# The last layer's radial features made inside the third layer's edge loop

**Profile.** How to read it: one execution, slowest core, us unless ns; L and a number is a source line. 1 busy time by engine, 2 the same in 40 slices (tenths; PEclk the granted TensorE clock), 3 DMA queues, 4 the chain that set the end, 5 groups by cost and what they waited for, 6 DMA issues and landing times. The chain is left out here.

```text
span 8929.5 us, 158572 instructions
## 1 busy us (share of the span) xinstructions
PE 7045.3 (79%) x41668; PEld 5973.5 (67%) x41668; DVE 5955.9 (67%) x24801; ACT 4550.2 (51%) x14545; POOL 5509.9 (62%) x6658
## 2 busy tenths in 40 slices
PE   0303888888889889999989997788777777777777
PEld 0203777777777776777767776688666666666765
DVE  4403777777788875555666665566688888888873
ACT  0002666666666654555556665588644444444432
POOL 6877888888865535777567774244455555555540
PEclk9999999999999987999999997555588888888885
DMA  5332333333322211222222221122222222222220
GB/s 212 77 64 51 55 53 54 53 53 54 53 45 41 41 26 44 55 55 55 38 55 60 60 60 32 42 49 49 53 48 49 49 49 49 48 49 49 49 35 10
DMA packets 685141, 473.97 MB, mean 53 GB/s; under 512 B 312707, under 2 KB 641592, under 8 KB 684003
## 3 DMA queue, kind: packets, MB, share of 16 engines
q0 software_dynamic: 256000, 249.17, 15.5%
q1 hardware_dynamic: 418178, 188.98, 9.1%
q10 hardware_dynamic: 10078, 25.68, 0.8%
HBM read 364.19 MB, written 97.24 MB: 52 GB/s over the span
## 5 line engine op out<-in xcount | busy, mean ns | idle before, releaser
L1269 POOL DMA_INDIRECT l_edges_message<-target_table,l_edges_rows x880 | 1411.4, 1604 | 268.0 <-issue 267.7
L816 PE MATMUL l_edges_sums<-l_edges_prod,l_edges_hot 128*125 128x192 f32 (+1 forms) x7040 | 1172.8, 320 | 8.0 <-DVE l_edges_prod L875 7.7
L1516 ACT ACTIVATE l_edges_logits_turned<-l_edges_head_logits 12x256 bf16<-12x256 f32 (+1 forms) x440 | 164.2, 373 | 1830.6 <-PE l_edges_head_logits L1371 1830.6
L816 PEld LDWEIGHTS l_edges_sums<-l_edges_prod,l_edges_hot 128*125 128x125 f32 x7040 | 1087.9, 188 | 10.1 <-issue 9.6
L1259 POOL DMA_INDIRECT l_edges_message<-message_table,l_edges_rows x880 | 873.7, 993 | 349.0 <-issue 331.7
L729 POOL DMA_INDIRECT l_edges_message<-message_table,l_edges_rows x880 | 870.4, 989 | 253.3 <-issue 214.6
L1536 ACT ACTIVATE l_edges_vectors_by_y<-l_edges_message,l_edges_rows 128x96 f32<-128x96 f32 x2640 | 742.7, 360 | 462.1 <-DMA l_edges_message<-target_table,l_edges_rows 462.1
L778 ACT ACTIVATE l_edges_hot<-l_edges_hot,l_edges_rows 128x125 f32<-128x125 f32 x3080 | 936.8, 390 | 4.9 <-POOL l_edges_hot L741 4.9
L1358 PE MATMUL l_edges_dense<-l_edges_dense_v,l_edges_tensor_turned 128*128 128x128 f32 x5280 | 923.4, 321 | 0.0
L1358 PEld LDWEIGHTS l_edges_dense<-l_edges_dense_v,l_edges_tensor_turned 128*128 128x128 f32 x5280 | 837.2, 229 | 64.3 <-issue 61.7
L1334 PE MATMUL l_edges_turned<-k_consts,l_edges_tensor_product 128*128 128x128 f32 x5280 | 731.9, 284 | 110.9 <-ACT l_edges_tensor_turned L1486 95.0
(11 more groups left out here) (370 smaller groups left out, 18113.0 us busy)
## 6 DMA issues: line engine op xcount, KB each, us to landing
l_edges_rows<-rows_by_dst SPq DMA_DIRECT2D x660, 90.0 KB, 2.2
l_edges_message<-message_table,l_edges_rows POOLq DMA_INDIRECT x1760, 2.6
rows_by_dst<-front_pad_d SPq DMA_DIRECT2D x20, 990.0 KB, 17.8
l_radial_rows<-rows_by_dst SPq DMA_DIRECT2D x220, 90.0 KB
place_row_buffer<-in_edge_rows_dram SPq DMA_DIRECT2D x50, 328.1 KB
rows_by_src<-front_pad_s ACTq DMA_DIRECT2D x20, 759.0 KB, 12.5
l_edges_rows<-rows_by_src SPq DMA_DIRECT2D x220, 69.0 KB
l_edges_message<-target_table,l_edges_rows POOLq DMA_INDIRECT x880, 3.7
```

The costliest lines, as they stand in the source:

```text
L816: last = pe.matmul(out[0:PB, bank, col:col + n], hot[b][:, u, y, :], m, start=u == 0, stop=u == 1, skip_group_check=True)
L1269: pool.indirect_dma_start(out=msg[s][:, u, :], out_offset=None, in_=k.table_dst, in_offset=bass.IndirectOffsetOnAxis(ap=rows[s][:, u, R_DS ...
```

**Timings so far.**

| What | us |
|---|---|
| median of 3 runs | 8935.36 (8932.18 to 8943.38) |
| profiled execution | 8931.55 |
| its span | 8929.5 |
| TensorE busy | 7045.3 |
| VectorE busy | 5955.9 |
| ScalarE busy | 4550.2 |
| GpSimd busy | 5509.9 |

**Computes.**

```python
h = silu(_ln(edge_scalars @ rw1 + rb1, rg1, rbe1))      # last layer (L3): 64 values an edge
h = silu(_ln(h @ rw2 + rb2, rg2, rbe2))
w = h @ rw3 + roff
...
hid = silu(edge_scalars @ fc_w1 / sqrt(64))              # third layer (L2), the same edge_scalars
w = hid @ fc_w2 / sqrt(64)
w1, w2, w3, w4, w5 = split(w, [64, 128, 160, 192])
es, ev = h_s[edge_src], h_v[edge_src]
...                                                      # products of w, es, ev with edge_attr
agg_s = segment_sum(mid_s, edge_dst, n) / sqrt(16)
agg_v = segment_sum(mid_v, edge_dst, n) / sqrt(16)
```

**Modification.**

`radial_hidden` is removed. Its stages become methods of a class `Radial`, and the L2 loop calls them group by group, on the rows and the transposed scalars that it already has. Both norm stages share one PSUM bank for the products and one for the flipped tiles, the L2 sums have one PSUM buffer where they had two, and VectorE adds the sums at the head of its iteration. In iteration i SyncE issues the store of group i - 11, then the load of group i.

```diff
+class Radial:
+
+
+    MUL, VAR, NORM, FLIP, SILU, OUT = (1, 6), (2, 7), (3, 8), (4, 9), (5, 10), 11
+
+    def __init__(self, k, feat):
+        self.k, self.feat = k, feat
+        self.cen = [[k.sb(f"centred{n}{s}", [128, 2, 64]) for s in range(RING)] for n in range(2)]
+        self.sq = [k.sb(f"squares{n}", [128, 2, 64]) for n in range(2)]
+        self.var = [[k.sb(f"variance{n}{s}", [128, 2]) for s in range(2)] for n in range(2)]
+        self.tan = [[k.sb(f"radial_tanh{n}{s}", [64, GE]) for s in range(2)] for n in range(2)]
...
+        self.p_mul = k.ps("radial_product", [128, 2, 256])
+        self.p_flip = k.ps("radial_flipped", [128, 2, GE])
...
+    def beside(self, n, g):
+
+        return min(g + 5, NG - 1) if n else g - 5
+
+    def bank(self, pe, emptied, n, g, each):
+
+        if past(g, 1):
+            pe.wait_ge(emptied[n], g * each)
+        if n == 0 and g > 5:
+            pe.wait_ge(emptied[1], (g - 5) * each)
+
+    def store(self, sp, at):
+        g, s, r = at
+        sp.wait_ge(self.silued[1], g + 1)
+        sp.dma_start(self.k.hidden[ds(g * 64, 64), :], self.hid[1][s][0:64, :]).then_inc(self.out_done[s], 16)
+
...
+    def power(self, pool, n, at):
+        g, s, r = at
+        pool.wait_ge(self.vard[n], 2 * g + 2)
+        v = self.var[n][s % 2][:]
+        pool.tensor_tensor(v, v, self.k.half[:, 0:2], ALU.pow).then_inc(self.powed[n], 1)
+
+    def multiply(self, pe, n, at):
+        g, s, r = at
+        if n == 0:
+            src = self.feat[s % 2]
+        else:
+            pe.wait_ge(self.silued[0], g + 1)
+            src = self.hid[0][s]
+        self.bank(pe, self.cent, n, g, 1)
+        for u in range(2):
+            last = pe.matmul(self.p_mul[:, n, u * 64:u * 64 + 64], src[:, u * 128:u * 128 + 128],
+                             self.k.wt(f"l3_rw{n + 1}"), start=True, stop=True, skip_group_check=True)
+        last.then_inc(self.mul[n], 1)
+
+    def flip(self, pe, n, at):
+        g, s, r = at
+        pe.wait_ge(self.normed[n], g + 1)
+        self.bank(pe, self.affined, n, g, 2)
+        for u in range(2):
+            last = pe.transpose(self.p_flip[0:64, n, u * 128:u * 128 + 128], self.cen[n][s][:, u, :],
+                                self.k.const("ident"))
+        last.then_inc(self.flipped[n], 1)
+
+    def affine(self, act, n, at):
+        g, s, r = at
+        b = s % 2
+        for m, count in ((n, g + 1), (1 - n, self.beside(n, g) + 1)):
+            if count > 0:
+                act.wait_ge(self.flipped[m], count)
+        if past(g, 2):
+            act.wait_ge(self.silued[n], g - 1)
+        src = self.p_flip[0:64, n, :]
+        act.activation(self.tan[n][b][:], src, ACT.Tanh, scale=self.gb[:, 2 * n:2 * n + 1],
+                       bias=self.gb[:, 2 * n + 1:2 * n + 2]).then_inc(self.affined[n], 1)
+        act.activation(self.z[n][b][:], src, ACT.Identity, scale=self.k.wt(f"l3_rg{n + 1}"),
+                       bias=self.k.wt(f"l3_rb{n + 1}")).then_inc(self.affined[n], 1)
+
+    def centre(self, act, n, at):
+        g, s, r = at
+        for m, count in ((n, g + 1), (1 - n, self.beside(n, g) + 1)):
+            if count > 0:
+                act.wait_ge(self.mul[m], count)
+        if past(g, RING):
+            act.wait_ge(self.flipped[n], g - RING + 1)
+        act.activation(self.cen[n][s][:], self.p_mul[:, n, 0:128].rearrange("p (u f) -> p u f", u=2),
+                       ACT.Copy).then_inc(self.cent[n], 1)
+
...
+    def square(self, dve, n, at):
+        g, s, r = at
+        dve.wait_ge(self.cent[n], g + 1)
+        if past(g, 1):
+            dve.wait_ge(self.vard[n], 2 * g)
+        dve.tensor_tensor(self.sq[n][:], self.cen[n][s][:], self.cen[n][s][:], ALU.mult)\
+            .then_inc(self.squared[n], 1)
+
+    def reduce(self, dve, n, at):
+        g, s, r = at
+        dve.wait_ge(self.squared[n], g + 1)
+        if past(g, 2):
+            dve.wait_ge(self.normed[n], g - 1)
+        dve.tensor_reduce(self.var[n][s % 2][:], self.sq[n][:], AX_X, ALU.add).then_inc(self.vard[n], 1)
+
+    def scale(self, dve, n, at):
+        g, s, r = at
+        v = self.var[n][s % 2][:]
+        dve.wait_ge(self.vard[n], 2 * g + 1)
+        dve.tensor_scalar(v, v, 1 / 64, EPS, ALU.mult, ALU.add).then_inc(self.vard[n], 1)
+
+    def norm(self, dve, n, at):
+        g, s, r = at
+        dve.wait_ge(self.powed[n], g + 1)
+        dve.tensor_tensor(self.cen[n][s][:], self.cen[n][s][:],
+                          self.var[n][s % 2][:].unsqueeze(2).to_broadcast([128, 2, 64]), ALU.mult)\
+            .then_inc(self.normed[n], 1)
+
+    def silu(self, dve, n, at):
+        g, s, r = at
+        b = s % 2
+        dve.wait_ge(self.affined[n], 2 * g + 2)
+        if past(g, RING):
+            if n == 1:
+                dve.wait_ge(self.out_done[s], r * 16)
+            else:
+                dve.wait_ge(self.mul[1], g - RING + 1)
+        dve.scalar_tensor_tensor(self.hid[n][s][0:64, :], self.tan[n][b][:], 1.0, self.z[n][b][:],
+                                 ALU.add, ALU.mult).then_inc(self.silued[n], 1)
+
+
-def late_edges(k, tag, rows_dram, width, block_of, gather_col, local_col, y_cols, silu, acc):
+def late_edges(k, tag, rows_dram, width, block_of, gather_col, local_col, y_cols, silu, acc, beside=False):
...
-        feat = [k.sb(f"features{s}", [64, GE]) for s in range(2)]
+        feat = [k.sb(f"features{s}", [65 if beside else 64, GE]) for s in range(2)]
...
-        pa = [k.ps(f"sums{s}", [128, 2, 512]) for s in range(2)]
+        NP = 1 if beside else 2
+        pa = [k.ps(f"sums{s}", [128, 2, 512]) for s in range(NP)]
+        radial = Radial(k, feat) if beside else None
+
+        def radials(eng, j, c, *stages):
+            for stage, lags in stages:
+                for n in range(2):
+                    at = group(j, c, lags[n])
+                    if at and beside:
+                        stage(eng, n, at)
...
         @block.sync
         def _(sp):
             def body(j, c):
-                g, s, r = group(j, c, 0)
+                at = group(j, c, Radial.OUT)
+                if at and beside:
+                    radial.store(sp, at)
+                at = group(j, c, 0)
+                if not at:
+                    return
+                g, s, r = at
                 if past(g, RING):
                     sp.wait_ge(hots, g - RING + 1)
                     sp.wait_ge(turned, g - RING + 1)
                     sp.wait_ge(gathered[s], r * 32)
                 sp.dma_start(rows[s][:], view[ds(g, 1)].rearrange("a p u w -> p (a u) w"))\
                     .then_inc(row_in[s], 16)
-            steps(sp, body, 0)
+            steps(sp, body, Radial.OUT if beside else 0)
+            if beside:
+                radial.stored(sp)

...
+                if beside:
+                    radials(pool, j, c, (radial.power, Radial.VAR))
+            steps(pool, body, Radial.VAR[1] if beside else 1)

...
+                        if beside:
+                            act.wait_ge(radial.mul[0], g - 1)
+                    act.activation(feat[s % 2][0:64, :], p1[s % 2][0:64, 0, :], ACT.Copy).then_inc(copied, 1)
...
+                if beside:
+                    radials(act, j, c, (radial.centre, Radial.MUL))
+                    radials(act, j, c, (radial.affine, Radial.FLIP))
...
+                if beside:
+                    radials(pe, j, c, (radial.multiply, Radial.MUL))
+                    radials(pe, j, c, (radial.flip, Radial.FLIP))
...
-                    if past(g, 2):
+                    if past(g, NP) and not beside:
                         pe.wait_ge(added, g * 2 - 2)
-                    out = pa[b]
+                    out = pa[b % NP]

                     for y, bank, col in ((0, 0, 0), (1, 0, 160), (2, 1, 0), (3, 1, 192)):
+                        if past(g, 1) and beside and col == 0:
+                            pe.wait_ge(added, g * 2 - 1 + bank)
...
+            def add(j, c):
+                at = group(j, c, 4)
+                if at:
+                    g, s, r = at
+                    b = s % 2
+                    blk = dve.value_load(block_of[0:1, ds(g, 1)], min_val=0, max_val=NB - 1)
+                    dve.wait_ge(summed, g + 1)
+                    dve.wait_ge(added, g * 2) if past(g, 1) else None
+                    for bank, lo, n in ((0, 0, 352), (1, 352, 384)):
+                        part = acc[:, ds(blk, 1), lo:lo + n]
+                        dve.tensor_tensor(part, part, pa[b % NP][0:PB, bank, 0:n].unsqueeze(1), ALU.add)\
+                            .then_inc(added, 1)
+
             def body(j, c):
+                if beside:
+                    add(j, c)
                 at = group(j, c, 1)
...
+                if beside:
+                    radials(dve, j, c, (radial.norm, Radial.NORM), (radial.silu, Radial.SILU),
+                            (radial.square, Radial.VAR), (radial.reduce, Radial.VAR),
+                            (radial.scale, Radial.VAR))
+                else:
```

(164 more changed lines are left out.)

**Predicted.** The prediction took a ring of waits through SyncE's store before load, 6.8 us a group, to bound the merged L2 loop: 8,935 - 721 (stage removed) + 530 (longer loop) + 25 (draining) = 8,769 us, range 8,620 to 8,890.

**After the run.** The kernel now needs 1.4% less time.

| What | before | after |
|---|---|---|
| median, us | 8937.31 (8932.18 to 8943.38) | 8813.24 (8803.82 to 8819.61) |
| ratio, 95% interval | | 0.9861 (0.9848 to 0.9874) |
| span of the profiled execution, us | 8929.5 | 8817.8 |
| TensorE busy, us | 7045.3 | 6859.6 |
| mean granted TensorE clock | 0.871 | 0.891 |

The change saves 124 us. The spans differ by 112 us, and the trace shows where. In the kernel before, the radial loop's first load was issued at 5679.07 us and the first load of the last layer's edge loop at 6417.36: 738 us are gone. Against that, the L2 loop with its set-up ran from its first load at 4492.65 to the DMAs that open the node stage at 5475.56 before, 983 us, and from 4496.48 to 6107.19 after, 1,611 us: 628 us longer. 628 - 738 is nearly the whole difference.

A forecast was written before the change was run, and what follows sets the result against it.

The forecast's parts named there:

- The ring: Merged L2 loop: silu, SyncE's store, load, transpose, products, next silus; 2.92 + 1.2 + 2.66 = 6.8 us a group, 1,490 a loop.
- The bound without the ring: Merged L2 loop by busy times alone: TensorE at most 5.8 us a group, loop some 1,280 us, kernel near 8,540.
- the 1.5 allowed for: TensorE in the merged L2 loop: radial work, 2.9 us a group at half clock, takes about 1.5 at full clock.
- the clock, taken as full or as half: TensorE in the merged L2 loop: full clock expected, as L2 matmuls remain most of the mix; half clock the alternative.
- The sum: Whole kernel: 8,935 - 721 + 530 + 25 = 8,769 us.
- the rival to it: Merged L2 loop stays at half clock: TensorE needs 11.6 us a group, kernel near 9,810 us; about one chance in ten.
- 530 were reckoned: L2 loop: growth of 530 us, to 1,490 us at 6.8 us a group.
- 25 for the draining: End of the L2 loop: seven more iterations at half of 6.8 us each, 25 us added.
- The removed stage: The separate radial stage before the change: its removal takes 721 us off the kernel.

**Why the prediction held, and which step was off.**

The kernel became 124 us faster since a stage of 738 us went away while the L2 loop, which took its work, grew by 628. The main cause of so small a gain is one line's place. Moving the radial work into the L2 loop was worth 436 us: with the load issued before the store the kernel took 8498.5 us, against 8934.5 before. The change as made gives 315 us of that back, since SyncE issues the store of an old group before the load of the next rows, and the store waits for a silu that VectorE runs late in the iteration.

- **The ring, foretold at 6.8 us a group.** The prediction saw a ring of waits: SyncE's store waits for VectorE's silu, the load stands behind the store, TensorE's transpose waits for the load, and VectorE's products and next silus come behind the transpose. It added 2.92 us from transpose to products, 1.2 for two norms and two silus and 2.66 from the silus' end to the next transpose. Where the clock stayed full, the turn measured 6.76 us: 4.07 from the transpose to the silus' end and 2.69 from there to the next transpose. The path was the right one too: with the silus moved behind VectorE's squares, sums and scalings, some 1.1 us of work, the median turn grew from 6.87 to 7.80 us and the kernel to 9002.6; with the load first the same move cost nothing (8496.8 against 8498.5). The Trainium skill, in "Perfetto Trace Analysis" under "DMA Optimizations", says that in loops it may make sense to give one DMA-issuing engine the inputs and another the outputs. No run here shows that, as both stayed on SyncE.
- **The bound without the ring.** The prediction gave TensorE at most 5.8 us a group from busy times, and by that alone 8,540 us for the kernel. With the load issued before the store the loop takes 5.63 us a group, TensorE always busy, and 8498.5 us. The radial work thus costs TensorE 5.63 - 4.35 = 1.28 us a group in the merged loop, against the 1.5 allowed for.
- **The step that missed: the clock, taken as full or as half.** The sum held TensorE at full clock, and the rival to it was a loop at half clock throughout, near 9,810 us. What came lies between: the clock fell to 0.50 for a few microseconds in many groups, and was 0.88 over the loop. In one such group it read 0.67, 0.50, 0.50 and 0.63 in four successive microseconds, which takes 1.70 us of full-clock work from TensorE; with the 5.63 us that its own work takes at full clock (measured with the load first) that makes 7.33 us by estimate, and the group took 7.30. Of the 203 groups past the loop's filling, 122 without a fall took 6.80 us on average and 81 with one took 7.75; 81 x 0.95 is 77 us. Here the ring's waits cost more than their own length, as TensorE ran slower behind many of them. With the load first there was no wait, and the clock stood at 1.00 from 4,700 to 5,700 us. The Trainium skill, in "TensorE: Matmul & The Clock Gate" under "HAM oscillation — how this bites in real kernels", describes a loop with longer waits, each of which, a wait for a DMA, sends the clock down, so that the matmuls behind it start at the lower level. The trace agrees in part: from 4700 to 5950 us no group without a wait saw a fall. But in the group told above, which began with a wait of 1.14 us for the rows, TensorE started at 1.00 and fell to 0.50 only about 1 us later, and from 5320 to 5510 us 28 such waits had no fall behind them.
- **What the loop grew by, against the sum.** The 77 us are about what the sum lacks: from VectorE's first to its last silu for the L2 weights the loop grew by 604 us (951.8 before, 1,556.2 after), where 530 were reckoned; its first groups, shorter while the stages fill, gave a little back. The other 24 us of the 628 are 18 of draining and 6 of set-up; the prediction had 25 for the draining and no term for the set-up, so that this sum came out by some luck.
- **The removed stage, a small miss the other way.** `radial_hidden` was counted at 721 us, the window of its busy times; from its first load to the first load of the next loop it was 738, as its last stores were still being issued up to 6414.8 us.

Together: 73 us more in the loop and 17 us more removed than reckoned make 56 us in the traces; by the medians the result lies 44 us above the forecast of 8,769, within its range of 8,620 to 8,890. The two misses have opposite signs, and in part they cancel.

**What to carry to other kernels.**

When two loops are merged, write down for each engine's in-order stream what every issue waits for: an issue that waits late in the iteration must not stand before one that the next iteration starts with. Busy times per iteration give the bound (here 5.8 us by rows, 5.63 measured), but the period is the longest ring through all streams (here 6.8 us by rows, 6.76 measured at full clock), and it can be added up from the profile before as well. Where the ring leaves TensorE waiting turn after turn, allow for a lowered clock on top: here it made 7.11 us a turn on average.

**What the runs showed of the hardware.**

The same radial matmuls and transposes ran at half clock when they had a loop of their own: 0.50 throughout, although TensorE was busy for 642 of 721 us, 2.9 us a group. Beside the L2 matmuls, with TensorE never idle, they ran at 1.00 and cost 1.28 us. By an estimate from these rows, the clock alone takes the 2.9 us to 1.45. The transposes that are no longer done twice took 0.63 us a group at half clock (131.4 us in 207 groups), so by estimate 0.32 at full clock, which would leave 1.13; why it is 1.28 stays open.

What makes the clock fall after one wait and not after another stays open. The length of the wait does not tell: from 4700 to 5950 us TensorE waited for the rows in 110 groups, 1.09 us on average in the 65 in which the clock then fell and 1.08 in the 45 in which it did not. Most of these 45 lie together: from 5316 to 5516 us TensorE waited in each group and the clock stayed at 1.00, and in the stretches on either side it was 0.91 and 0.85. With the silus later in VectorE's iteration, and waits of mostly about 2 us, it was 0.85 from 4,716 to 6,116 us. No run here changed the clock by itself.
